# A shorter last tile pair, a reordered end and per-column token lists in a two-layer kernel

### What does this kernel compute?

```python
scores = xn @ w_router.T
scores_topk, idx = jax.lax.top_k(scores, 2)
weights = softmax(scores_topk)
up = xn @ w_up[idx].T              # (u, gate)
out = sum(w_down[idx] @ (u * silu(gate)) * weights)
# layer 1
q = l2norm(xn @ w_q) * q_scale; k = l2norm([null_k, xn @ w_k]) * k_scale
attn = softmax(q @ k.T * 8 + alibi + causal mask)
out = (attn @ [null_v, v]) @ w_out
```

### Which lines change?

Layer 0 gathers, transposes and multiplies 39 tiles: the last pair has one. The token lists are made by two operations per column, each with a scalar per partition, in place of broadcast operations over many columns; `named` and GpSimd's multiplication in layer 1 are gone, and in layer 0 `source` comes before `slots`. The outputs of the last quad but one are transposed a step earlier and projected a step later; the last quad's are normalised, transposed, copied and projected in two halves.

```diff
+        def outputs_at(s):
+            return [m for m in quad_at(s, 8) if m != LAST - 1] + [m for m in quad_at(s, 7) if m == LAST - 1]
+        def projected_at(s):
+            return [m for m in quad_at(s, 10) if m != LAST - 1] + [m for m in quad_at(s, 11) if m == LAST - 1]
+        def turned_bank(a, m):
+            return b_y if m < LAST else (b_front if a else b_y)[:, 0:2 * P]
+        def parts_out(m):
+            return [(0, 2), (2, 4)] if m == LAST else [(0, 4)]
+        def parts_of(s):
+            return range(2 if s < PAIRS - 1 else 1)
...
-                for t in range(2):
+                for t in parts_of(s):
                     sorted_tile(0, s, 2 * s + t, rows_in[s % 4][:, t], rows_loaded[s % 4])
...
-                nc.vector.tensor_copy(where_n[:], where_u[:]).then_inc(*f("where"))
-
-            def mark_tiles(layer):
+                nc.vector.tensor_copy(where_f[:], where_u[:]).then_inc(*f("where"))
+
+            def list_chunk(layer, q):
...
-                nc.vector.tensor_tensor(named, lanes_n[:, 0:SLOTS].unsqueeze(1).to_broadcast([P, 2 * TILES, SLOTS]),
-                                        where_n[:, 1].unsqueeze(2).to_broadcast([P, 2 * TILES, SLOTS]), ALU.is_equal).then_inc(*routes[layer]("marked"))
...
-                nc.vector.tensor_tensor(lane_room(layer, q), lanes_n[:].unsqueeze(1).to_broadcast([P, CHUNK, P]),
-                                        where_n[:, 0, CHUNK * q:CHUNK * q + CHUNK].unsqueeze(2).to_broadcast([P, CHUNK, P]), ALU.is_equal)\
-                    .then_inc(lane_hit, 1)
+                for c in range(CHUNK):
+                    k = CHUNK * q + c
+                    nc.vector.tensor_scalar(numbered[:, k], lanes_n[:, 0:SLOTS], where_f[:, 1, k:k + 1], tokens[:, k:k + 1], ALU.is_equal, ALU.mult)
+                    ins = nc.vector.tensor_scalar(lane_room(layer, q)[:, c], lanes_n[:], where_f[:, 0, k:k + 1], None, ALU.is_equal)
+                ins.then_inc(lane_hit, 1)
...
-            mark_tiles(0)
-            dve.wait_ge(*ROUTED("marked"))
-            nc.vector.tensor_tensor(numbered, named, token_names(), ALU.mult).then_inc(named_set, 1)
             for q in range(CHUNKS):
-                lane_chunk(0, q)
+                list_chunk(0, q)
+            sources(0)
             slots(0)
-            sources(0)
...
-                if s == SOURCE0 + 1:
-                    pool.wait_ge(*ROUTED("marked", 1))
-                    nc.gpsimd.tensor_tensor(numbered, named, token_names(), ALU.mult).then_inc(named_set, 1)
...
-                    nc.vector.tensor_tensor(o_half[m % 2].rearrange("p (h d) -> p h d", h=HALF), b_pv.rearrange("p (h d) -> p h d", h=HALF),
-                                            heads8.unsqueeze(2).to_broadcast([P, HALF, DH1]), ALU.mult).then_inc(dve_norm, 1)
+                    for a, e in parts_out(m):
+                        cols_of, heads = slice(a * P, e * P), slice(2 * a, 2 * e)
+                        nc.vector.tensor_tensor(o_half[m % 2][:, cols_of].rearrange("p (h d) -> p h d", d=DH1),
+                                                b_pv[:, cols_of].rearrange("p (h d) -> p h d", d=DH1),
+                                                heads8[:, heads].unsqueeze(2).to_broadcast([P, 2 * (e - a), DH1]), ALU.mult).then_inc(dve_norm, 1)
...
-                nc.vector.tensor_copy(oT[:].rearrange("p a q -> p (a q)"), b_y).then_inc(dve_oT, 1)
+                    for i, (a, e) in enumerate(parts_out(m)):
+                        dve.wait_ge(pe_oT, m + 1 + i)
+                        nc.vector.tensor_copy(oT[:, a:e].rearrange("p a q -> p (a q)"), turned_bank(a, m)).then_inc(dve_oT, 1)
...
-                    for a in range(4):
-                        ins = nc.tensor.matmul(b_op, oT[:, a], wout1[:, m % 2 * 4 + a], start=(a == 0), stop=(a == 3))
+                    for i, (first, end) in enumerate(parts_out(m)):
+                        pe.wait_ge(dve_oT, m + 1 + i)
+                        for a in range(first, end):
+                            ins = nc.tensor.matmul(b_op, oT[:, a], wout1[:, m % 2 * 4 + a], start=(a == 0), stop=(a == 3))
```

More of the change, by code:

```diff
@@ L133, in build @@
         where_u = sb("where_u", [P, 2, 2 * TILES], U32)
-        where_n = sb("where_n", [P, 2, 2 * TILES], F16)
+        where_f = sb("where_f", [P, 2, 2 * TILES])
         lanes_n = sb("lanes_n", [P, P], F16)
-        tokens_n = sb("tokens_n", [P, 2 * TILES], F16)
         source = [sb(f"source{i}", [P, SLOTS], U32) for i in range(2)]
@@ L211, in xaT_of @@
             return qkT[:, (B + g) * S:(B + g + 1) * S] if g < 2 else prT_all[:, (g - 2) * S:(g - 1) * S]
-        named, numbered = (moe_buf[:, i * TILES * SLOTS:(i + 1) * TILES * SLOTS].bitcast(F16).rearrange("p (c t) -> p c t", t=SLOTS)
-                           for i in range(2))
+        numbered = moe_buf[:, 0:TILES * SLOTS].bitcast(F16).rearrange("p (c t) -> p c t", t=SLOTS)
         raw_qk = v[:].rearrange("p t n -> p (t n)")
@@ L274, in build @@
         kept = [sem(f"kept{i}") for i in range(2)]
-        lane_hit, lanes_read, named_set, numbers_set = sem("lane_hit"), sem("lanes_read"), sem("named_set"), sem("numbers_set")
+        lane_hit, lanes_read, numbers_set = sem("lane_hit"), sem("lanes_read"), sem("numbers_set")
         lanes_copied, lanes_turned = sem("lanes_copied"), sem("lanes_turned")
@@ L283, in build @@
         rows_taken = [sem(f"rows_taken{i}") for i in range(2)]
-        PAIRS_LOADED, PAIRS_STORED, ROWS_TAKEN = 32 * PAIRS // 4, 16 * PAIRS // 2, 16 * 2 * T * B // 2
+        PAIRS_STORED, ROWS_TAKEN = 16 * PAIRS // 2, 16 * 2 * T * B // 2
         end_first, end_set, out_stored = sem("end_first"), sem("end_set"), sem("out_stored")
@@ L337, in batch_in @@
             return [g] if 0 <= g < B else []
+        LAST = 4 * B - 1
+        def outputs_at(s):
[6 more added lines that the diff above has]
+            return [(0, 2), (2, 4)] if m == LAST else [(0, 4)]
         def step_at(s, late):
@@ L369, in build @@
         PLACES = ["both", "rank", "before", "fill", "ntile", "upto", "base", "first", "place", "own0", "own1", "posf0", "posf1", "pos",
-                  "lane", "tile", "where", "marked", "past", "slotf", "slots", "source"]
-        routes = [progress("route0", ["lg", *FIRST(0), "rest", *FIRST(1), "gap", *PLACES, "den", "w0", "w1", "share"]),
+                  "lane", "tile", "where"]
+        SLOTTED = ["past", "slotf", "slots"]
+        routes = [progress("route0", ["lg", *FIRST(0), "rest", *FIRST(1), "gap", *PLACES, "source", *SLOTTED, "den", "w0", "w1", "share"]),
                   progress("route1", ["lg", "top", "shift", "sum", "rsum", "prob", "grp", *FIRST("g0"), "grest", *FIRST("g1"), "gmask", "masked",
-                                      *FIRST(0), "rest", *FIRST(1), *PLACES, "den", "rden", "share"])]
+                                      *FIRST(0), "rest", *FIRST(1), *PLACES, *SLOTTED, "source", "den", "rden", "share"])]
         def ROUTED(name, layer=0):
@@ L398, in build @@
         pair_h, pair_l = (xa_h, xf_h), (xa_l, xf_l)
+        def parts_of(s):
+            return range(2 if s < PAIRS - 1 else 1)
+        PAIRS_LOADED = [sum(16 * len(parts_of(s)) for s in range(i, PAIRS, 4)) for i in range(4)]
         def pair_th(s):
@@ L405, in pair_half @@
             return pair_up[s % 2][:].rearrange("p (t n) -> p t n", t=2)[:, :, which * HID:(which + 1) * HID]
-        def token_names():
-            return tokens_n[:].unsqueeze(2).to_broadcast([P, 2 * TILES, SLOTS])
         LANE_RING = (8, 4)
@@ L525, in _ @@
             for i in range(4):
-                pool.wait_ge(rows_loaded[i], PAIRS_LOADED)
+                pool.wait_ge(rows_loaded[i], PAIRS_LOADED[i])
             pool.wait_ge(bias_added, 4)
@@ L663, in _ @@
             nc.scalar.activation(lanes_n[:], lanes, ACT.Copy).then_inc(numbers_set, 1)
-            nc.scalar.activation(tokens_n[:], tokens, ACT.Copy).then_inc(numbers_set, 1)
             row_sds(0)
@@ L1045, in mark_tiles @@
                 else:
-                    dve.wait_ge(numbers_set, 2)
-                nc.vector.tensor_tensor(named, lanes_n[:, 0:SLOTS].unsqueeze(1).to_broadcast([P, 2 * TILES, SLOTS]),
-                                        where_n[:, 1].unsqueeze(2).to_broadcast([P, 2 * TILES, SLOTS]), ALU.is_equal).then_inc(*routes[layer]("marked"))
-            def lane_chunk(layer, q):
-                dve.wait_ge(*ROUTED("where", layer))
+                    dve.wait_ge(numbers_set, 1)
                 if q >= LANE_RING[layer]:
                     dve.wait_ge(lanes_read, layer * CHUNKS + q - LANE_RING[layer] + 1)
-                nc.vector.tensor_tensor(lane_room(layer, q), lanes_n[:].unsqueeze(1).to_broadcast([P, CHUNK, P]),
-                                        where_n[:, 0, CHUNK * q:CHUNK * q + CHUNK].unsqueeze(2).to_broadcast([P, CHUNK, P]), ALU.is_equal)\
-                    .then_inc(lane_hit, 1)
+                for c in range(CHUNK):
[3 more added lines that the diff above has]
```

(40 more changed lines are left out.)

### What does the profiler show before the change?

One profiled execution on the slowest core, in us unless ns is written; L12 is line 12 of the kernel. 1 busy time (PEld: TensorE's weight loads), 2 busy tenths in 40 slices (PEclk: granted clock), 3 DMA queues, 4 the chain that ended last, 5 costly groups with the idle time before them and its releaser, 6 DMA issues.

```text
span 638.3 us, 13356 instructions
## 1 busy us (share of the span) xinstructions
PE 558.2 (87%) x3760; PEld 438.7 (69%) x3760; DVE 424.1 (66%) x1531; ACT 431.9 (68%) x1200; POOL 351.2 (55%) x302
## 2 busy tenths in 40 slices
PE   2417899986899988898999999999999999999797
PEld 1406688774667767665777778777777787877575
DVE  5785855475888776889755664566555565687653
ACT  3724786444877878676677777777767776887562
POOL 3617874235878696435554634554454443688810
PEclk9999999997899999999999999999999999999999
DMA  8602234410111013000000000000011100011200
GB/s 306 225 8 55 67 96 76 136 63 1 38 31 30 6 34 101 0 2 2 14 17 27 26 23 22 28 24 22 23 30 26 26 14 10 26 55 54 67 6 10
DMA packets 26326, 29.13 MB, mean 46 GB/s; under 512 B 3920, under 2 KB 22384, under 8 KB 25744
## 3 DMA queue, kind: packets, MB, share of 16 engines
q1 hardware_dynamic: 21680, 18.89, 9.4%
q0 software_dynamic: 4576, 9.38, 6.1%
HBM read 19.94 MB, written 8.32 MB: 44 GB/s over the span
## 4 chain that ended last, share of the span: by engine, by line
PE 56%; DVE 17%; POOL 14%; issue 9%; ACT 2%; DMA 1%; SPq 0%; POOLq 0%; DVEq 0%; ACTq 0%
PE b_last L1827 8%; PE b_upB L1812 7%; POOL taken L628 5%; PE b_rest L1876 4%; PE b_upB L1798 4%; POOL moe_buf L505 4%; PE b_last L1690 3%; PE b_rest L1665 3%; POOL rn L577 3%; PE b_upA L1745 2%; PE b_upA L1483 2%; PE b_rest L1847 2%; PE b_last L1483 2%; PE b_rest L1624 2%; PE b_upA L1484 2%
## 5 line engine op out<-in xcount | busy, mean ns | idle before, releaser
L877 ACT ACTIVATE prb<-prb,mneg 128x130 f32<-128x130 f32 (+1 forms) x256 | 114.6, 449 | 94.6 <-DVE mneg L1426 94.2
L577 POOL TENSOR_TENSOR rn<-ss,halves 128x8 f32<-128x8 f32 x64 | 107.1, 1674 | 96.8 <-DVE ss L1364 96.0
L1426 DVE CUSTOM_DVE_ANT_0 prb<-b_upB,bias 128x130 f32<-128x130 f32 (+1 forms) x256 | 81.6, 356 | 112.2 <-PE b_upB L1812 111.9
L505 POOL DMA_INDIRECT moe_buf<-normal_rows,source x79 | 79.8, 1010 | 93.2 <-PE b_rest L1779 63.0
L1827 PEld LDWEIGHTS b_last<-v,prT_all 128*128 128x128 f32 x768 | 100.1, 192 | 15.0 <-DVE qs_all L1412 8.6
L1827 PE MATMUL b_last<-v,prT_all 128*128 128x64 f32 x768 | 101.5, 268 | 5.4 <-DVE qs_all L1412 5.4
L1812 PE MATMUL b_upB<-qkT 64*128 64x258 f32 (+1 forms) x512 | 77.9, 381 | 1.1 <-DVE pnT L1436 1.1
L886 ACT ACTIVATE prT_all<-b_rest 128x512 f32<-128x512 f32 (+1 forms) x128 | 61.4, 479 | 6.7 <-PE b_rest L1876 6.0
L1876 PE MATMUL b_rest<-cst,prb 128*128 128x128 f32 x384 | 63.5, 275 | 0.0
L1876 PEld LDWEIGHTS b_rest<-cst,prb 128*128 128x128 f32 x384 | 47.6, 150 | 17.3 <-issue 16.9
L1812 PEld LDWEIGHTS b_upB<-qkT 64*128 64x128 f32 x512 | 39.2, 187 | 24.6 <-issue 18.1
(11 more groups left out here) (330 smaller groups left out, 1271.2 us busy)
## 6 DMA issues: line engine op xcount, KB each, us to landing
expert_rows<-moe_buf SPq DMA_DIRECT2D x20, 128.0 KB, 1.9
expert_rows<-moe_buf SPq DMA_DIRECT2D x39, 64.0 KB, 1.5
bias<-w_up SPq DMA_DIRECT2D x1, 2048.0 KB, 9.5
down<-w_dn SPq DMA_DIRECT2D x2, 1024.0 KB, 10.4
moe_buf<-w_up SPq DMA_DIRECT2D x4, 512.0 KB, 4.0
moe_buf<-normal_rows,source POOLq DMA_INDIRECT x79, 2.6
qk<-x SPq DMA_DIRECT2D x8, 128.0 KB, 4.2
v<-w_qk SPq DMA_DIRECT2D x1, 1024.0 KB, 12.2
```

The lines of the kernel that those rows point to most:

```text
L505: nc.gpsimd.indirect_dma_start(out=room, out_offset=None, in_=normal_rows[layer], in_offset=bass.IndirectOffsetOnAxis(ap=source[layer][:, ...
L577: nc.gpsimd.tensor_tensor(rn[hs], ss[hs], halves[:], ALU.pow).then_inc(pool_root, 1)
L877: nc.scalar.activation(prb[k % 3][:, i, 0:n], prb[k % 3][:, i, 0:n], ACT.Exp, scale=-1.0, bias=mneg[:, qt, h:h + 1], accum_out=lsum[:, qt, ...
L1426: nc.vector.tensor_tensor_reduce(prb[k % 3][:, i, 0:n], b_sim[i][:, 0:n], bias[:, h, KEYS - n:KEYS], 1.0, FMAX, ALU.add, ALU.min, mneg[:, ...
```

### How long did it take before?

| what | value |
|---|---|
| time, median of 3 | 641.19 us |
| profiled execution: its time, its span | 640.25 us, 638.3 us |
| TensorE matmul busy | 558.2 us (87%) |
| VectorE busy | 424.1 us (66%) |
| ScalarE busy | 431.9 us (68%) |
| GpSimd busy | 351.2 us (55%) |
| layer 0's last pair, first tile: its up matmuls start (timeline) | 112.23 us |
| the same pair, second tile: its up matmuls start | 113.01 us |
| start of the next matmul after that pair's up matmuls | 113.72 us |
| the pair's four hidden transposes (TensorE) | 0.60 us |
| the pair's down matmuls, both tiles | 1.15 us |
| last store: issue, end of the span | 636.11 us, 638.3 us |

### What was predicted before the run?

The prediction took the chain of waits to run through all three changed places, so gains and losses reach the end: 641.2 + 1.9 - 1.3 - 1.6 + 0.5 = 640.7 us; it forecast 640.3 us, range 636.5 to 645.0 us.

### What happened to the run time?

Slower: a run takes 1.6% more time than it did.

The changed kernel takes 651.47 us (median of 8 runs, 649.92 to 655.39) against 641.24 us before: the ratio is 1.0162 with a 95% interval of 1.0140 to 1.0184, so it is 10.2 us slower. The profiled execution took 652.22 us, its span is 650.4 us.

What follows compares the result with a forecast made beforehand.

Steps and rivals of the forecast that it cites:

- Layer 0's list: Layer 0's token list on VectorE: 64 operations at 0.16 us, 10.3 us for 7.8 us, 2.5 us lost, 0.6 regained.
- The earlier copy: Layer 0's token list is copied out before `slots`, said to give back 0.6 us of the 2.5 us lost.
- Layer 1's list: Layer 1's lists: perhaps 1.5 us more VectorE work, GpSimd's multiplication gone, counted as 0.5 us lost.
- The pace: Layer 1's list steps: TensorE said to set the pace most of the time, so 1.5 us more costs 0.5 us.
- The single last tile: Layer 0's last pair without its second tile: fewer up matmuls, transposes and down matmuls, 1.3 us saved on the path.
- The new end: Kernel end: last normalisation some 0.9 us earlier and its four following operations overlapped in halves, together 1.6 us saved.
- the halves: Last normalisation to addition, 3.4 us in sequence: overlap saves about 1.0 us, less 0.3 us for the moved projection.
- case for the slower side: Layer 0's small operations cost 0.26 us each, 16.6 us in all, 8.8 us more than before: near 648 us.

### Why was the prediction wrong?

The prediction was 640.3 us, a little less than before; measured were 651.5 us, 10.2 us more than before. The main cause of the 10.2 us is the way the token lists are made. With both lists made by broadcast operations again and all else of the change kept, the kernel took 641.1 us in place of 651.5 us; with layer 1's alone it took 646.4 us. So layer 0's list costs 5.3 us and layer 1's 5.1 us, each to about 1 us. Of the two operations per column, the one on 40 columns with two scalars brings most of it: with only the lanes per column the kernel took 642.6 us.

- Layer 0's list, said to cost 1.9 us net (0.16 us for each of 64 operations, less 0.6 us for copying the list earlier). The mechanism was right, the sizes were not. The lane operation took 0.16 us, the numbered one 0.20 us although it writes only 40 columns, and the pair 0.36 us: 11.6 us against 7.8 us. The prediction took the narrowness of the operations as a saving, but the narrower of the two took longer; it also has a second scalar, and the two were not varied apart. The Trainium skill says of this, under "The TRN2 errata — SBUF-src ops pay a fixed extra latency per instruction" on the page "VectorE: DVE Perf Modes", that many small tiles pay the cost once per tile; the trace agrees in so far as the columns do not set the time: 0.20 us went to 40 columns and 0.16 us to 128. The earlier copy gave nothing: with the lists by broadcast the list was out 0.8 us earlier (42.48 against 43.26 us), but the second gather then ran beside VectorE's split of the weights and took 1.93 us in place of 0.95 us, and the third began at 47.31 us, as before (47.27 us). The traces show 3.8 us for this list (the third gather of the changed kernel began at 51.09 us); the medians say 5.3 us. The profiled execution of the kernel that keeps only this list per column was its fastest, and TensorE's clock falls in other places from one execution to the next; which of them make up the difference stays open.
- Layer 1's list, said to cost 0.5 us, from 1.5 us more work on VectorE in steps where TensorE mostly sets the pace. This is the step that failed, in both halves. The work: its operations held VectorE for 13.3 us in place of 8.1 us, 5.2 us more. The prediction's own 0.16 us for each of 64 operations, 10.3 us, would already have been some 4 us more than the one marking operation (1.5 us) and eight chunks (4.9 us) that VectorE had before, as GpSimd did the multiplication. The pace: no row was given for it, and the only figure at hand was the mean busy share, 66%. In the stretch itself VectorE was busy for 15.4 of 16 us in the kernel before, and for 18.8 of 19 us in the changed one, where TensorE ran 0.82 of the first 3 us, and the granted clock then was 0.58 over 4 us and 0.72 over 6 us. Steps 40 to 45 lost 6.1 us in the trace; with that list by broadcast again they lost nothing and the clock did not fall. Of the 6.1 us, 3.6 us came in steps with the clock all but whole and the rest in the two with a fall in them; how much of that rest is the clock was not separated. With the same operations over eight steps the loss there was still 3.2 us. GpSimd's multiplication went, as the prediction said, and with it a delay of 1.7 us on VectorE (a copy beside it had taken 1.83 us in place of 0.17 us); the 5.2 us outweighed it.
- The single last tile, said to save 1.3 us. It saved 0.7 to 0.85 us: in the kernel with broadcast lists and the old order of waits the third gather of layer 0's rows started as before, and the first gather of the layer's results 0.85 us earlier (121.67 against 122.52 us), of which 0.17 us was there before the last pair's matmuls began (112.06 against 112.23 us). That 39 tiles are enough is arithmetic: the 4096 rows fill 32 tiles, and eight experts' part-full tiles can add at most 7.
- The new end, said to save 1.6 us: 0.9 us from taking a projection out of the way and 0.7 us from the halves. It saved 1.4 us: the same kernel is 0.7 us ahead at step 127 and 2.1 us at the end of the span. From the last normalisation to the last addition it took 2.9 us in place of 3.4 us, so the halves gave 0.5 us and the rest came ahead of them.
- What the prediction did not see at all: the split into parts put the waits in another order for every quad, not for the last alone. With the old order the kernel took 638.9 us in place of 641.1 us. In the new order TensorE's transposes started 0.10 us later after the signal that comes last, and VectorE's copy of them 0.07 to 0.08 us later; between steps 50 and 100 this put the kernel with broadcast lists 1.5 us further behind, and with the old order nothing. The other 0.7 us of the 2.2 us are not placed; the clocks of the two profiled executions differ too.

So by medians the useful parts of the change are worth 2.3 us (638.9 us against 641.2 us), the order of the waits costs 2.2 us and the lists 10.3 us. The prediction's case for the slower side was that the small operations cost 0.26 us each in layer 0, which gave 648 us. It had one of the two places right, but the operations there took 0.18 us on average, and layer 1, which that case left aside, brought the other half.

### What carries over to other kernels?

Price an operation in the stretch where it goes, by what the engine has free there, and not by its share of the whole span: an engine at 66% was at 96% just where the work was added. Before replacing a broadcast operation over a thousand columns by many narrow ones, measure one of them, with all its scalars, and multiply by their number. And when code is wrapped in a loop for a special case, keep the order of the waits as it was for all the other passes, since they pay for a change too; whether the wait that comes last should be written first or last is read from the trace, as the faster order here had it last ahead of the transposes and first ahead of their copy.

### What did the runs show of the hardware?

- An operation with two scalars per partition on 40 columns of 16 bits held VectorE for 0.20 us, longer than one with a single scalar on 128 columns (0.16 us).
- One wait instruction more, for waits long fulfilled, between the wait that comes last and its instruction delayed TensorE by 0.10 us (0.25 against 0.15 us from release to start). VectorE's copy started 0.09 us after its signal when a wait instruction of its own carried the wait, and 0.02 us after it when the copy itself did.
- VectorE and GpSimd hold each other up. In the changed kernel a lane operation whose row elsewhere shows 0.25 us took 1.13 us while a multiplication of GpSimd's ran beside it, as the timeline shows:

```profile
302.89 1.07 POOL L316 TENSOR_TENSOR qk<-qk,rn 128x512 f32<-128x512 f32 x1
302.89 1.13 DVE L1065 TENSOR_SCALAR th<-lanes_n,where_f 128x128 f16<-128x128 f16 x1
303.94 0.28 DVE L1064 TENSOR_SCALAR moe_buf<-lanes_n,where_f,cst 128x40 f16<-128x40 f16 x1
```

The next operation on VectorE starts as GpSimd's ends. The kernel before has the same: a copy of 12 columns that takes 0.17 us elsewhere took 1.83 us and ended with GpSimd's multiplication.

```profile
289.99 2.33 POOL L605 TENSOR_TENSOR moe_buf<-moe_buf,tokens_n 128x1280 f16<-128x1280 f16 x1 [5.26 <-DVE moe_buf L1047]
290.51 1.83 DVE L1459 COPY pn<-prb 128x12 f32<-128x12 f32 x1
```

The other way round, in the kernel with broadcast lists and the old order of waits, GpSimd's second gather was held while VectorE split weights (43.71 to 46.17 us):

```profile
43.71 2.46 DVE L977 SCALAR_TENSOR_TENSOR up_l<-bias,small,up_h 128x1024 fp32r<-128x1024 f32 x2
...
45.07 1.93 POOL L530 DMA_INDIRECT moe_buf<-normal_rows,source  x1 [0.30 <-issue]
47.31 0.95 POOL L530 DMA_INDIRECT moe_buf<-normal_rows,source  x1 [0.30 <-issue]
```
